# Weighing each step of a state-space scan by itself: 18 joined GpSimd instructions given up

## The chip, the cores and the metric

The kernel runs on all 8 cores of one Trainium2 chip. The batch has 32 sequences; each core computes 4 of them, one after the other, and no core talks to another. The metric is the device time in microseconds (us) of the slowest core. Three runs of the kernel before gave 490.62, 491.3 and 492.66 us (median 491.3). The engines are named as in the profile: PE is TensorE, DVE is VectorE, ACT is ScalarE, POOL is GpSimd, SP is SyncE, which issues most transfers.

## The reference, cut to what matters

For each sequence of 512 tokens by 256 features the result is `xn + x' + mamba(...) + ffn(...)`, where both branches read normalised input. The part that this case is about is the scan inside the Mamba branch (D_INNER 512, D_STATE 16):

```python
def step(h, inp):
    dt_t, B_t, C_t, u_t = inp
    dA = jnp.exp(dt_t[..., None] * A)
    h = h * dA + (dt_t * u_t)[..., None] * B_t[:, None, :]
    y = jnp.einsum('bdn,bn->bd', h, C_t)
    return (h, y)
```

Around it stand two layer norms, an input projection, a causal convolution of 4 taps, SiLU, a small projection to dt, B and C, softplus, a gate, an output projection, and a feed-forward branch of hidden size 768 with int32 weights. All of it is float32.

## The kernel before, in words

**Layout.** The 512 inner channels are 4 tiles of 128 partitions, the 512 tokens lie along the free dimension. The 16 states are taken in 8 pairs. A *step* is one tile with one pair of states, so a sequence has 4 x 8 = 32 steps and a core has 128; they are numbered here 0 to 127 in the order in which they run, step = 32 x sequence + 8 x tile + pair, with sequences, tiles and pairs counted from 0 (step 94 is sequence 2, tile 3, pair 6).

**One step** passes through four engines:

1. ACT makes the decay, exp(delta x A), twice 128 x 511 (L939), into a ring in SBUF or into the one PSUM buffer `decay_p`.
2. The *drive*, delta x u x B, 128 x 1024. `STEP_KINDS` says who makes it: DVE (L1105, kinds "s" and "d") or POOL (L1244, kind "p"; 46 of the 128 steps).
3. DVE scans (L1135): h = decay x h + drive along the tokens, 128 x 1024, into slot step % 8 of the ring `h`. For a step of kind "p" it waits until POOL's drive is made.
4. POOL *weighs* (L1231): h is multiplied in place by C, which stands broadcast in `BC`. Then PE adds h to the sum of its tile (L723, 8 transposing matmuls of 128 x 128 into `y_du`).

When a tile's 8 steps are summed, DVE gates the sum (`YGATE`, L1070). The ring `h` has 8 slots: a drive or a scan into a slot waits until PE has summed the step that held it 8 steps before. The slots of `BC` are refilled by DMA from `rows_out` as soon as the last step that reads them is weighed.

**Order.** Each engine runs its instructions in the order in which they are written; a wait holds up all behind it. What order that is comes from tables: four plans (`FIRST_PLAN` to `LAST_PLAN`, one a sequence) say before or after which step each other piece of work stands on each engine, and these pieces overlap two sequences: the norms, projections and convolution of a sequence run during the last third of the one before. `DRIVE_SPOTS` says after which step's slot each drive is made. On POOL the loop over the steps is: the drives due before this step, `weigh`, the drives due after it, and then the plan's pieces, which on POOL are `RSTD` (L1186, the power of -0.5 that the norms need) and most of the `DU` products (L1206, delta x u).

**Joining.** `WEIGH_JOINED` has a mark for each step. `weigh` at a step marked "j" issues nothing (it returns), and at the step after it issues one instruction over both slots of `h` and both slots of `BC`, 128 x 2048, which waits for the scan of the later step and adds 2 to the semaphore `weighted`. 18 steps are marked and valid: 4, 13, 30, 32, 38, 42, 44, 49, 67, 70, 78, 85, 92, 104, 106, 113, 121 and 123.

Of the kernel before, what the change touches and what calls it, by code (L numbers as in the profile page):

```python
# [210 lines left out]
def banks_of(pe_stages, plans):  # L211
# [41 lines left out]
]  # L253
POOL_CONV = [(0, 0)]
WEIGH_JOINED = [
    ["....j..j", ".....j..", ".......j", "......j."],
    ["j.....j.", "..j.j..j", ".j......", ".......j"],
    ["...j..j.", "......j.", ".....j.j", "....j..j"],
    ["........", "j.j.....", ".j......", ".j.j...."],
]  # L260


# [1053 lines left out]
```

## Time and profile before

| what | value |
|---|---|
| median of three runs | 491.3 us |
| the profiled execution, its own time | 489.23 us |
| span of its slowest core (core 3), first to last instruction | 487.4 us |
| PE busy | 454.7 us (93%) |
| DVE busy | 454.5 us (93%) |
| ACT busy | 370.9 us (76%) |
| POOL busy | 430.7 us (88%) |
| mean granted TensorE clock, cores 0 to 3 | 0.867 to 0.872 |
| mean granted TensorE clock, cores 4 to 7 | 0.927 to 0.989 |

The execution's own time holds 1.8 us outside the span (489.23 - 487.4). A busy share is a mean over the span; DVE and POOL have most of their idle time in the first 60 us, where the first sequence has nothing to overlap with, and in the last 10. In the rows below, times are from the span's start; "idle before" in square brackets is how long the engine did nothing before an instruction, and what by the profile ended it.

### The profile page before, as it was taken

To read this page: it belongs to the slowest core of one execution; us is meant where nothing else is said; L and a number is where in the kernel's file an instruction comes from. 1 tells how busy PE (TensorE), PEld (TensorE's weight loads), DVE (VectorE), ACT (ScalarE), POOL (GpSimd) and SP (SyncE) were. 2 spreads that over 40 slices of the span, in tenths; PEclk is the share of its full clock that TensorE was granted. 3 is DMA by queue.
4 is the path that set the end of the run, shared out by engine and by line. 5 is a ranking of instruction groups with operands and counts; after the bars stand their busy time and mean duration, and the time that the engine had idled before them with its cause. 6 is when DMAs were issued, how large, how long until landed. Compare 5 with 4: busy or idle time off the path is not lost.

```text
span 487.4 us, 6320 instructions; the slowest of 8 cores (481.0 to 487.4 us)
## 1 busy us (share of the span) xinstructions
PE 454.7 (93%) x2184; PEld 327.1 (67%) x2184; DVE 454.5 (93%) x362; ACT 370.9 (76%) x549; POOL 430.7 (88%) x185
## 2 busy tenths in 40 slices
PE   8989988999999998989799999999999898988886
PEld 7436756677568876476468876767657785646774
DVE  4768999899999999999999999999899999999994
ACT  3799999679997689599799679779898665675530
POOL 2307999999899999969899999999989999999991
PEclk9887886888888899999988888888888889899999
DMA  7678101001486511001278510100373902000001
GB/s 216 226 219 311 56 0 44 1 0 45 108 278 207 163 43 45 0 2 43 56 261 274 165 44 1 44 1 0 67 276 112 300 24 67 0 0 1 2 0 44
DMA packets 16800, 45.64 MB, mean 94 GB/s; under 512 B 1264, under 2 KB 11376, under 8 KB 12928
## 3 DMA queue, kind: packets, MB, share of 16 engines
q1 hardware_dynamic: 16480, 44.98, 29.5%
q8 instruction: 17, 0.28, 0.2%
q10 hardware_dynamic: 288, 0.26, 0.2%
q14 instruction: 15, 0.12, 0.1%
HBM read 39.99 MB, written 5.24 MB: 93 GB/s over the span
## 4 chain that ended last, share of the span: by engine, by line
POOL 34%; PE 31%; issue 13%; DVE 11%; ACT 8%; DMA 2%; POOLq 0%; DVEq 0%; ACTq 0%; SPq 0%
POOL h L1231 23%; POOL h L1244 8%; PE general L582 7%; DVE h L1135 7%; PE y_du L723 6%; PE general L589 6%; DVE drive L1105 3%; ACT L749 3%; PE general L611 2%; PE general L622 2%; ACT decay L939 2%; PE general L635 2%; PE y_du L703 2%; DMA BC<-rows_out 2%; ACT decay_p L939 1%
## 5 line engine op out<-in xcount | busy, mean ns | idle before, releaser
L1231 POOL TENSOR_TENSOR h<-h,BC 128x1024 f32<-128x1024 f32 (+1 forms) x110 | 296.0, 2715 | 9.9 <-DVE h L1135 9.5
L723 PEld LDWEIGHTS y_du<-eye,h 128*128 128x128 f32 x1024 | 129.9, 152 | 44.5 <-issue 22.1
L723 PE MATMUL y_du<-eye,h 128*128 128x128 f32 x1024 | 146.1, 296 | 13.8 <-POOL h L1231 11.4
L1135 DVE TENSOR_TENSOR_SCAN h<-decay,drive 128x1024 f32<-128x1024 f32 x66 | 150.2, 2276 | 2.3 <-issue 1.4
L1135 DVE TENSOR_TENSOR_SCAN h<-decay_p,h 128x1024 f32<-128x1024 f32 x60 | 136.4, 2274 | 2.8 <-POOL h L1244 1.4
L939 ACT ACTIVATE decay_p<-DELTA,negA 128x511 f32<-128x511 f32 x120 | 77.8, 681 | 34.1 <-DVE h L1135 33.7
L939 ACT ACTIVATE decay<-DELTA,negA 128x511 f32<-128x511 f32 x136 | 89.7, 711 | 0.7 <-DVE h L1135 0.6
L1105 DVE TENSOR_TENSOR drive<-y_du,BC 128x1024 f32<-128x1024 f32 x66 | 80.5, 1219 | 2.3 <-ACT y_du L889 1.5
L749 ACT ACT_TABLE_LOAD x50 | 64.2, 1283 | 2.5 <-PEq L1312 1.7
L1244 POOL TENSOR_TENSOR h<-YGT,BC 128x1024 f32<-128x1024 f32 x26 | 61.4, 2370 | 0.0
L582 PE MATMUL general<-XNT,W_u 128*128 128x512 f32 x96 | 51.3, 667 | 3.5 <-DVE HG L1038 3.3
L582 PE MATMUL general<-XNT,W_g 128*128 128x512 f32 x96 | 51.3, 672 | 1.0 <-ACT XN L742 1.0
L589 PE MATMUL general<-W_d,HG 128*128 128x256 f32 x192 | 51.0, 422 | 1.1 <-ACT YGT L742 0.9
L1244 POOL TENSOR_TENSOR h<-XC,BC 128x1024 f32<-128x1024 f32 x20 | 47.3, 2369 | 1.9 <-DMA BC<-rows_out 1.1
L589 PEld LDWEIGHTS general<-W_d,HG 128*128 128x128 f32 x192 | 39.8, 213 | 9.7 <-issue 2.6
L622 PE MATMUL general<-W_in,XHT 128*128 128x128 f32 x256 | 35.4, 301 | 0.8 <-DVE CPRE L1022 0.5
L622 PEld LDWEIGHTS general<-W_in,XHT 128*128 128x128 f32 x256 | 33.9, 215 | 3.1 <-issue 3.1
L1022 DVE SCALAR_TENSOR_TENSOR CPRE<-general,vecs,CPRE 128x511 f32<-128x511 f32 (+2 forms) x39 | 28.5, 744 | 6.3 <-ACT CPRE L806 5.4
L582 PEld LDWEIGHTS general<-XNT,W_u 128*128 128x128 f32 x96 | 18.6, 209 | 22.6 <-issue 16.2
L589 PE MATMUL general<-W_out,YGT 128*128 128x256 f32 x128 | 33.3, 412 | 0.3 <-ACT YGT L916 0.3
L582 PEld LDWEIGHTS general<-XNT,W_g 128*128 128x128 f32 x96 | 19.2, 215 | 19.8 <-issue 16.6
L611 PE MATMUL general<-XHT,W_in 128*128 128x512 f32 x56 | 29.3, 662 | 1.7 <-DVE CPRE L1022 1.1
(104 smaller groups left out, 450.4 us busy)
## 6 DMA issues: line engine op xcount, KB each, us to landing
BC<-rows_out SPq DMA_DIRECT2D x30, 1024.0 KB, 7.8
XHT<-out SPq DMA_DIRECT2D x4, 512.0 KB, 3.8
out<-XHT SPq DMA_DIRECT2D x8, 256.0 KB, 2.2
CPRE<-x SPq DMA_DIRECT2D x3, 512.0 KB, 11.1
out<-CPRE SPq DMA_DIRECT2D x3, 512.0 KB, 2.9
W_in<-w_in SPq DMA_DIRECT2D x2, 512.0 KB, 9.3
rows_out<-xp_rows SPq DMA_DIRECT2D x8, 128.0 KB, 3.6
HG<-w_gate SPq DMA_DIRECT2D x1, 768.0 KB, 8.8
```

The lines of the kernel that those rows point to most:

```text
L582: last = pe.matmul(bank[0:w.shape[-1], :], w, moving(c), start=(c == 0), stop=(c == tiles - 1))
L589: last = pe.matmul(bank[:, t * D:(t + 1) * D], moving(c)[:, (2 * half + t) * P:(2 * half + t + 1) * P], weight(c), start=(start and c == t ...
L611: last = pe.matmul(bank[:, :], W_in[:, c, i * P:(i + 1) * P], XHT[:, c, :], start=(c == 0), stop=(c == KD - 1))
L622: last = pe.matmul(bank[:, t * P:(t + 1) * P], XHT[:, c, t * P:(t + 1) * P], W_in[:, c, DI + i * P:DI + (i + 1) * P], start=(c == 0), stop ...
L723: last = pe.matmul(yT[:, t * P:(t + 1) * P], h[:, (STEPS * b + s) % H_RING, j, t * P:(t + 1) * P], eye[:, :], is_transpose=True, start=(pa ...
L749: act.preload_act_table_set(needed)
L939: last = nc.scalar.activation(place[:, j, 1:L], DELTA[:, tile, 1:L], ACT.Exp, scale=negA[:, tile, n:n + 1])
L1022: nc.vector.scalar_tensor_tensor(out=CPRE[:, i, j:L], in0=bank[:, 0:L - j], scalar=taps[:, i, K - 1 - j:K - j], in1=CPRE[:, i, j:L], op0=A ...
L1105: nc.vector.tensor_tensor(made, du_from.to_broadcast([P, 2, L]), b_from, ALU.mult).then_inc(drive_made, 1)
L1135: nc.vector.tensor_tensor_scan(h[:, g % H_RING, :, :].rearrange("p a b -> p (a b)"), decayed.rearrange("p a b -> p (a b)"), driven.rearran ...
L1231: nc.gpsimd.tensor_tensor(hs, hs, BC[:, n + 1 - steps:n + 1, 2:2 + states, :], ALU.mult).then_inc(weighted, steps)
L1244: nc.gpsimd.tensor_tensor(h[:, g % H_RING, :, :], du(tile).to_broadcast([P, 2, L]), BC[:, n, 0:2, :], ALU.mult).then_inc(pool_drive_made, 1)
```

## The change

The table of marks is emptied, so that `weigh` issues one 128 x 1024 instruction for each step (the last one, of step 127, is 128 x 512 as before):

```diff
 WEIGH_JOINED = [
-    ["....j..j", ".....j..", ".......j", "......j."],
-    ["j.....j.", "..j.j..j", ".j......", ".......j"],
-    ["...j..j.", "......j.", ".....j.j", "....j..j"],
-    ["........", "j.j.....", ".j......", ".j.j...."],
+    ["........", "........", "........", "........"],
+    ["........", "........", "........", "........"],
+    ["........", "........", "........", "........"],
+    ["........", "........", "........", "........"],
 ]
```

18 instructions of 128 x 2048 go and 36 of 128 x 1024 come. PE, DVE, ACT and SP have the same instructions in the same order as before. On POOL, the first of the two weighings now stands in the slot of its own step, which is ahead of whatever POOL does between the two steps. In 7 of the 18 places (steps 30, 32, 42, 85, 106, 121, 123) nothing stands between the two steps on POOL, and only the form changes. In 11 a drive, a `DU` or an `RSTD` stands between them and is now behind the first weighing; three of these are shown.

The start of the scan in sequence 0 on POOL. The run of `h<-h` ends before with step 3 and now with step 4; the two `h<-XC` are the drives of steps 6 and 10:

```order
 L1217 TENSOR_TENSOR CPRE<-CPRE,DELTA 128x509
 L1206 TENSOR_TENSOR XC<-DELTA,XC 128x512
-L1231 TENSOR_TENSOR h<-h,BC 128x1024 x4
+L1231 TENSOR_TENSOR h<-h,BC 128x1024 x5
 L1244 TENSOR_TENSOR h<-XC,BC 128x1024 x2
-L1231 TENSOR_TENSOR h<-h,BC 128x2048
+L1231 TENSOR_TENSOR h<-h,BC 128x1024
 L1186 TENSOR_TENSOR rstd<-norm_in,power 128x8
```

The weighing of step 4 has moved ahead of the two drives; that of step 5 is alone behind them.

The end of sequence 1's first tile on POOL, where the norms of sequence 2 are prepared (`rstd`) and `YGT<-DELTA,XC` is the product `DU` of sequence 1, tile 2:

```order
 L1244 TENSOR_TENSOR h<-XC,BC 128x1024
+L1231 TENSOR_TENSOR h<-h,BC 128x1024
 L1186 TENSOR_TENSOR rstd<-norm_in,power 128x8
 L1206 TENSOR_TENSOR YGT<-DELTA,XC 128x512
-L1231 TENSOR_TENSOR h<-h,BC 128x2048
+L1231 TENSOR_TENSOR h<-h,BC 128x1024 x3
+L1244 TENSOR_TENSOR h<-XC,BC 128x1024
```

The weighing of step 38 has moved ahead of `rstd` and of `DU`; the joined one (steps 38 and 39) is gone.

The end of sequence 2 on POOL; `XC<-DELTA,XC` is the `DU` of sequence 3, tile 0, and the `h<-YGT` and `h<-XC` behind it are the drives of step 94 (sequence 2) and step 97 (sequence 3):

```order
 L1206 TENSOR_TENSOR XC<-DELTA,XC 128x512
+L1231 TENSOR_TENSOR h<-h,BC 128x1024
 L1244 TENSOR_TENSOR h<-YGT,BC 128x1024
 L1244 TENSOR_TENSOR h<-XC,BC 128x1024
-L1231 TENSOR_TENSOR h<-h,BC 128x2048
-L1231 TENSOR_TENSOR h<-h,BC 128x1024 x3
+L1231 TENSOR_TENSOR h<-h,BC 128x1024 x4
```

The weighing of step 92 has moved ahead of the drives of steps 94 and 97; that of step 93 is the first of the four behind them.

## Rows read from the trace of the kernel before

**Rows 1.** The page: the span of the slowest core, core 3.

```profile
span 487.4 us, 6320 instructions; the slowest of 8 cores (481.0 to 487.4 us)
```

**Rows 2.** The page: busy time by engine; the chain that ended last, by engine.

```profile
PE 454.7 (93%) x2184; PEld 327.1 (67%) x2184; DVE 454.5 (93%) x362; ACT 370.9 (76%) x549; POOL 430.7 (88%) x185
...
POOL 34%; PE 31%; issue 13%; DVE 11%; ACT 8%; DMA 2%; POOLq 0%; DVEq 0%; ACTq 0%; SPq 0%
```

**Rows 3.** Windows: stretch, length, busy PE, PEld, DVE, ACT, POOL, clock, DMA share, GB/s.

```profile
60.00:175.00 115.00, 110.99 (x516) 81.81 (x514) 110.48 (x83) 96.41 (x143) 112.16 (x48) 0.80 0.29 90
275.00:375.00 100.00, 98.01 (x450) 69.24 (x448) 97.62 (x77) 83.61 (x126) 98.72 (x41) 0.81 0.19 61
```

**Rows 4.** Waits of PE: total us, times, longest us.

```profile
PE y_du L723 <- POOL h L1231: 11.4, 14, 2.1
```

**Rows 5.** POOL's instructions by line and form: busy us, mean ns, idle before.

```profile
L1231 POOL TENSOR_TENSOR h<-h,BC 128x1024 f32<-128x1024 f32 x91 | 213.6, 2368 | 4.8 <-DVE h L1135 4.6
L1231 POOL TENSOR_TENSOR h<-h,BC 128x2048 f32<-128x2048 f32 x18 | 81.7, 4545 | 5.0 <-DVE h L1135 4.9
```

**Rows 6.** POOL's timeline at the joined steps 67 and 68: start us, us, instruction.

```profile
279.17 4.54 POOL L1231 TENSOR_TENSOR h<-h,BC 128x2048 f32<-128x2048 f32 x1
283.66 1.65 POOL L1186 TENSOR_TENSOR rstd<-norm_in,power 128x8 f32<-128x8 f32 x1
```

**Rows 7.** Timeline of the start of the scan, 49 to 88 us.

```profile
49.61 4.68 POOL L1244 TENSOR_TENSOR h<-XC,BC 128x1024 f32<-128x1024 f32 x2
...
52.19 2.26 DVE L1135 TENSOR_TENSOR_SCAN h<-decay_p,h 128x1024 f32<-128x1024 f32 x1
...
56.92 0.38 DVE L982 BATCH_NORM_AGGREGATE moments<-stats 128x2 f32<-128x6 f32 x4
...
59.28 0.29 ACT L760 ACTIVATE norm_in<-moments,norm_bias 128x4 f32<-128x4 f32 x1
...
77.79 2.29 DVE L1135 TENSOR_TENSOR_SCAN h<-decay,drive 128x1024 f32<-128x1024 f32 x1 [1.07 <-issue]
...
87.23 4.55 DVE L1022 SCALAR_TENSOR_TENSOR CPRE<-general,vecs,CPRE 128x511 f32<-128x511 f32 x6 [1.38 <-ACT CPRE L806]
```

**Rows 8.** Timeline of the turn to sequence 2, 173 to 204 us.

```profile
173.03 1.65 POOL L1186 TENSOR_TENSOR rstd<-norm_in,power 128x8 f32<-128x8 f32 x1
...
174.72 0.21 ACT L766 ACTIVATE neg_rstd<-rstd 128x8 f32<-128x8 f32 x1 [1.12 <-POOL rstd L1186]
...
187.24 0.67 DVE L1070 TENSOR_TENSOR YGT<-y_du,Z 128x512 f32<-128x512 f32 x1
...
192.44 2.36 POOL L1244 TENSOR_TENSOR h<-XC,BC 128x1024 f32<-128x1024 f32 x1
...
196.91 2.26 DVE L1135 TENSOR_TENSOR_SCAN h<-decay_p,h 128x1024 f32<-128x1024 f32 x1
...
203.95 2.29 DVE L1135 TENSOR_TENSOR_SCAN h<-decay_p,h 128x1024 f32<-128x1024 f32 x1 [0.34 <-POOL h L1244]
```

**Rows 9.** Timeline of the turn to sequence 3, 359 to 383 us.

```profile
359.94 2.28 DVE L1135 TENSOR_TENSOR_SCAN h<-decay_p,h 128x1024 f32<-128x1024 f32 x1
...
362.96 1.28 POOL L1206 TENSOR_TENSOR XC<-DELTA,XC 128x512 f32<-128x512 f32 x1 [1.08 <-ACT direct L899]
...
364.19 2.38 POOL L1244 TENSOR_TENSOR h<-YGT,BC 128x1024 f32<-128x1024 f32 x1
...
366.51 2.37 POOL L1244 TENSOR_TENSOR h<-XC,BC 128x1024 f32<-128x1024 f32 x1
366.62 2.27 DVE L1135 TENSOR_TENSOR_SCAN h<-decay_p,h 128x1024 f32<-128x1024 f32 x1
...
369.37 0.69 DVE L1038 TENSOR_TENSOR HG<-general,HG 128x512 f32<-128x512 f32 x1 [0.47 <-PE general L582]
...
381.44 2.36 POOL L1244 TENSOR_TENSOR h<-XC,BC 128x1024 f32<-128x1024 f32 x1 [1.11 <-DMA BC<-rows_out]
...
382.50 2.29 DVE L1135 TENSOR_TENSOR_SCAN h<-decay_p,h 128x1024 f32<-128x1024 f32 x1 [0.37 <-issue]
```

## The prediction

> **What bounds the kernel now.** I read the spans first: all eight cores lie between 481.0 and 487.4 us, and the page shows the slowest, core 3 [rows 1]. Then the page: PE and DVE are busy 93% of the span and POOL 88%, and the chain that ended last runs through POOL for 34% of the span, PE for 31% and DVE for 11% [rows 2]. That suggests that POOL's work is time. The windows say it more carefully: between 60 and 175 us PE is busy 110.99 of 115 us, DVE 110.48 and POOL 112.16; between 275 and 375 us PE 98.01 of 100, DVE 97.62, POOL 98.72 [rows 3]. Three engines are full at once, so the question for every added or moved piece is whether it makes one of the others stand still. DVE is the one to watch. It has the scans, which everything follows, and in the second stretch it stands idle for 2.4 us in all; what makes DVE wait once behind the first 100 us is almost never won back. A busy POOL is no proof that POOL decides, since it can run some us behind the scans with DVE never waiting for it. What DVE needs of POOL are the 46 drives; PE needs the weighed h, and DVE needs PE's sums only 8 steps later.
>
> **The form.** A joined weighing takes 4545 ns, a single one 2368 ns, so each of the 18 splits adds 2 x 2368 - 4545 = 191 ns, 3.4 us in all [rows 5]. The rows overlap a little: from the start of a joined one to the start of what follows are 283.66 - 279.17 = 4.49 us [rows 6], and from one 128 x 1024 to the next 366.51 - 364.19 = 2.32 us [rows 9]. By starts a split costs 2 x 2.32 - 4.49 = 0.15 us, 2.7 us in all, and I take this, since it is what the next instruction has to wait. POOL stands idle before the weighings for 4.8 + 5.0 = 9.8 us, waiting for scans [rows 5]: each such wait wipes out what POOL had fallen behind. So I count 0 of the 2.7 us as time. Bounds: 0 and 2.7, the latter if POOL's backlog is never wiped out.
>
> The trace gives 2.7 us by starts and 3.4 us by durations. The Trainium skill ("Perfetto Trace Analysis", section "GPSIMD Engine Instruction") says to time GpSimd by the spacing of starts and not by the reported duration; by that rule the upper bound is 2.7, by the other it would be 3.4, and the sum is the same as this term stands at 0.
>
> **Order, sequence 0.** The weighing of step 4 now runs ahead of the drives of steps 6 and 10. These two start at 49.61 and take 4.68 us together, so the first ends at about 51.95, and the scan of step 6 starts at 52.19 [rows 7]. Pushed by 2.32 us, the drive ends at about 54.3 and DVE stalls for 2.1 us. Behind it stand the statistics for the norms of sequence 1, done at 57.30 (56.92 + 0.38), which ACT takes at 59.28 [rows 7]: there are 2.0 us of room, so that ACT, POOL's `rstd` and PE go on as before. DVE itself has idle time that others end: 1.07 us before 77.79 and 1.38 us before 87.23 [rows 7], together 2.45, more than 2.1. So 0, with 2.1 as the upper bound if the late scans hold up ACT's decays, which wait for them.
>
> **Order, the turn to sequence 2.** The weighing of step 38 runs ahead of `rstd`, so this starts 2.32 us later than 173.03; ACT had already waited 1.12 us for it [rows 8] and now waits 3.4. Behind it are the norms, PE's transposes, the projection and the convolution of sequence 2, and PE's sums of steps 38 and 39, which DVE's gate at 187.24 needs. DVE follows its work without a gap up to the scan of step 48, which waits 0.34 us for POOL's drive [rows 8]. I expect ACT and PE to take up most of the 2.32 us in their small gaps over some 15 us, the gate to be about 0.5 us late, and 0.34 of this to vanish in that wait: 0.2 us, between 0 and 2.3. The drive of step 47, pushed behind the weighing of step 44, ended at 192.44 + 2.36 = 194.80 and was needed at 196.91, so 2.11 us of room meet 2.32 us [rows 8]: 0.2 us that the same wait swallows. The drive of step 48 comes no later, as the splits of 38, 42 and 44 (3 x 0.15 us) are paid by a short wait of POOL before its `DU`, which the moved weighing now fills.
>
> **Order, the turn to sequence 3.** This is the term that decides. The scan of step 92 ends at 362.22, so its weighing is not ready while POOL waits for ACT, and it comes right behind the `DU` that starts at 362.96. Before, the drive of step 94 stood there, from 364.19 to 366.57, and its scan started at 366.62, 0.05 us after it [rows 9]. Now the weighing takes that place, the drive runs from 366.51 to 368.89, and the scan starts at about 368.94: DVE stalls for 2.3 us. Of this it gets back what it waited next for others, 0.47 us before 369.37 (PE) and 0.37 us before 382.50 [rows 9], where ACT was late. That leaves 2.32 - 0.84 = 1.5 us. I see no larger gap of DVE behind it, so they stay to the end. Bounds 1.1 (one more gap of 0.34 us on an output half is used) and 2.3 (nothing is given back). POOL gains here: its wait of 1.11 us for the transfer into `BC` [rows 9] goes, as the slot of step 92 comes free 7 us sooner. That is no time, as the scans are then what POOL waits for.
>
> **The other 15 places.** For steps 13, 67, 70, 78 and 113 the drive that is pushed by 2.32 us was made, when I count scans and drives along the timeline, well over 2.32 us before its scan, and for 104 it is a `DU` that nobody is waiting for. At step 49 POOL comes out ahead, since it weighed nothing while it waited for the scan of step 50. 0 each. On the end: the last weighings follow the last scans closely, before and after.
>
> **Sum.** 0 + 0 + 0.2 + 1.5 = 1.7 us, of which the 0.2 may be used up by waits of DVE for ACT later on; I take 1.5. The profiled execution took 489.23 us, so 490.7; it stands 2.1 us under the median of the runs shown, and from the median 491.3 I get 492.8 us.
>
> **Rivals.** (A) *POOL decides throughout*, as the chain with its 34% says [rows 2]: then every split costs its 0.15 us and the stall comes on top, 2.7 + 1.5 = 4.2, 495.5 us; half of the splits paid would give 2.9, 494.2. Against it: POOL's 9.8 us of waiting for scans. (B) *The late `rstd` comes through.* ACT is 84% busy in both stretches and PE 97 to 98% [rows 3]; if their gaps are too small, the projections, and DVE's convolution with them, are late by 1.5 to 2.3 us: 1.5 + 1.5 to 2.3 = 3.0 to 3.8, 494.3 to 495.1. For it: ACT was already waiting there. (C) *PE gains more than DVE loses.* PE waited 11.4 us in 14 waits for weighings [rows 4], and 18 steps now come 2.2 us sooner. If this brings ACT forward so that the `DU` at 362.96, for which POOL waited 1.08 us [rows 9], starts that much sooner, and saves DVE the 2.4 us of gaps in 275 to 375 us [rows 3], the stall is more than paid: 2.3 - 1.1 - 2.4 = -1.2; with the like in the stretch before 275 us, -2.7, 488.6 us. It decides from the point at which ACT's chain ahead of that `DU` starts with a sum on PE. Against it: DVE's gaps end on ACT's table loads and not on PE. (D) *Nothing to be seen*: the stall at step 94 is taken up as that at step 6 is, 0 to 0.5 us, 491.5 us.
>
> [...]
>
> **How the numbers follow.** The forecast as worked out has 50%, with its own range of 491.9 to 493.7; A 17%, B 15%, C 7%, D 11%. About 0.5%, 2.5 us, is what a measurement can tell from no change, so slower means over 493.8. A and B are mostly above it and a tenth of the forecast's own cases are: 0.32. Faster by over 0.5% is most of C: 0.06. The rest is 0.62. The range takes in the forecast, D, and most of A and B: 490.6 to 495.4.
>
> **What would show it.** Right: the scan of step 94 in the profile after starts as its drive ends, with an idle time of about 2.3 us before it and "<- POOL h L1244" behind; the wait for `BC` near 381 us is gone; the scan of step 6 has an idle time of about 2.1 us, and the gaps before 77.79 and 87.23 are gone; POOL's busy time is 3.4 us more and DVE's the same. Wrong: no wait at step 94; a wait of DVE for ACT's `CPRE` near 199 us (B); waits of DVE for POOL in many places between 275 and 345 us (A); idle time of DVE below that of before (C).

## The result, and the profile after

The changed kernel takes 493.04 us (median of 19 runs, 492.6 to 497.17) and the kernel before 491.1 us (19 runs beside them). The medians differ by 1.94 us. The ratio over all runs is 1.0054, which is 2.65 us, with a 95% interval of 1.0042 to 1.0067 (2.1 to 3.3 us). So the kernel is slower, clear of the noise; whether by more than the 2.5 us that I had called the bound is not decided, since the interval takes this in. 492.8 us had been forecast, with "no change" as the likeliest verdict.

The slowest core after is core 5, but its granted clock had been 0.927 before and is 0.860 after, so I compare core 3, which had nearly the same in both (0.867 and 0.863). Two cores of the profile after:

```profile
core 3: 490.4 us, clock 0.863
core 5: 492.2 us, clock 0.860
```

Core 3 goes from 487.4 to 490.4 us, 3.0 us more. By its busy times the work has hardly changed [rows 2]:

```profile
PE 456.7 (93%) x2184; PEld 329.2 (67%) x2184; DVE 454.4 (93%) x362; ACT 371.4 (76%) x549; POOL 433.1 (88%) x203
```

The weighing by itself, among POOL's instructions of core 3 by line and form (busy us, mean ns, idle before):

```profile
L1231 POOL TENSOR_TENSOR h<-h,BC 128x1024 f32<-128x1024 f32 x127 | 298.0, 2373 | 12.4 <-DVE h L1135 12.2
```

It had two forms before [rows 5], now one. POOL is busy for 2.4 us more (433.1 - 430.7), DVE for as much as before, and POOL now waits 12.4 us for scans where it had waited 9.8. So POOL is not where the time went. DVE's timeline shows it, first at the start of the scan (start us, us, instruction, idle before; the group at 86.24 is cut by the end of the window), then at the turn to sequence 2, then at the turn to sequence 3:

```profile
54.36 2.29 DVE L1135 TENSOR_TENSOR_SCAN h<-decay_p,h 128x1024 f32<-128x1024 f32 x1 [2.05 <-POOL h L1244]
...
78.26 2.29 DVE L1135 TENSOR_TENSOR_SCAN h<-decay,drive 128x1024 f32<-128x1024 f32 x1
...
86.24 3.73 DVE L1022 SCALAR_TENSOR_TENSOR CPRE<-general,vecs,CPRE 128x511 f32<-128x511 f32 x5
...
186.54 0.69 DVE L1070 TENSOR_TENSOR YGT<-y_du,Z 128x512 f32<-128x512 f32 x1 [0.29 <-PE y_du L723]
...
203.21 2.28 DVE L1135 TENSOR_TENSOR_SCAN h<-decay_p,h 128x1024 f32<-128x1024 f32 x1
...
368.95 2.29 DVE L1135 TENSOR_TENSOR_SCAN h<-decay_p,h 128x1024 f32<-128x1024 f32 x1 [2.22 <-POOL h L1244]
371.16 0.67 DVE L1038 TENSOR_TENSOR HG<-general,HG 128x512 f32<-128x512 f32 x1
...
385.48 2.29 DVE L1135 TENSOR_TENSOR_SCAN h<-decay_p,h 128x1024 f32<-128x1024 f32 x1 [1.58 <-issue]
```

Laid beside rows 7 to 9, each start is a reading of how late DVE is. Step 6: 54.36 against 52.19, 2.2 us late, after an idle time of 2.05 us. Step 13: 78.26 against 77.79, 0.5 us. The convolution behind it: 86.24 against 87.23, now 1.0 us early, as the waits of 1.07 and 1.38 us are gone. The scan of step 48: 203.21 against 203.95, still early. The scan of step 93 starts at 363.87 where it had started at 363.84: on this core all that came before has come to nothing. Then step 94: 368.95 against 366.62, 2.3 us late. The 0.47 us before the product at 371 are given back. But step 98 is at 385.48 against 382.50: 3.0 us late, and the idle time before it, which I had expected to shrink from 0.37 to 0, is 1.58. It stays at 3.0 to the end. POOL's timeline at the turn is as forecast:

```profile
363.00 1.27 POOL L1206 TENSOR_TENSOR XC<-DELTA,XC 128x512 f32<-128x512 f32 x1 [1.10 <-ACT direct L899]
364.23 2.38 POOL L1231 TENSOR_TENSOR h<-h,BC 128x1024 f32<-128x1024 f32 x1
366.55 2.37 POOL L1244 TENSOR_TENSOR h<-YGT,BC 128x1024 f32<-128x1024 f32 x1
...
381.27 2.37 POOL L1244 TENSOR_TENSOR h<-XC,BC 128x1024 f32<-128x1024 f32 x1
```

The drive of step 94 stands one weighing later, ends at 368.92, and the scan starts 0.03 us after it. The drive at 381.27 no longer waits for `BC`. What makes step 98 late stands on PE and ACT (core 3 again, start us, us, instruction, idle before):

```profile
372.07 4.56 PE L589 MATMUL general<-W_d,HG 128*128 128x256 f32 x12 [1.66 <-DVE HG L1038]
...
382.08 0.69 ACT L874 ACTIVATE DELTA<-general,vecs 128x512 f32<-128x512 f32 x1 [2.56 <-PE general L582]
382.79 1.28 ACT L749 ACT_TABLE_LOAD   x1
384.09 1.30 ACT L939 ACTIVATE decay_p<-DELTA,negA 128x511 f32<-128x511 f32 x2
```

Two windows of the same core (stretch, length, busy PE, PEld, DVE, ACT, POOL, clock, DMA share, GB/s):

```profile
367.00:371.00 4.00, 3.41 (x8) 1.20 (x6) 2.05 (x1) 3.97 (x6) 4.00 (x2) 0.81 0.77 270
...
374.00:377.00 3.00, 3.00 (x10) 2.33 (x9) 2.93 (x3) 2.79 (x4) 3.00 (x2) 0.51 0.71 180
```

DVE's late product (371.16) is what PE's down projection needs, so PE stands idle for 1.66 us. After that its granted clock is 0.51 between 374 and 377 us, 1.2 GHz, where it was 0.81 before the gap, and the 12 matmuls take 4.56 us. In the kernel before the same 12 ran without a wait (its timeline, PE):

```profile
370.31 3.41 PE L589 MATMUL general<-W_d,HG 128*128 128x256 f32 x12
```

and at 0.81 (its window, same columns):

```profile
370.00:374.00 4.00, 4.00 (x17) 3.14 (x17) 3.93 (x4) 3.92 (x6) 4.00 (x2) 0.81 0.00 0
```

4.56 - 3.41 = 1.15 us more, behind 1.76 us of later start (372.07 against 370.31). The projection of delta behind it on PE, and with it ACT's softplus (382.08), its table load and the decay of step 98 (384.09), are late by as much, and the scan of step 98 waits.

This second part is not on every core. Core 0 of the same execution has the same stall (2.19 us before step 94) and the same idle PE, but its clock does not fall. Its PE, its window at 374 us, and its scan of step 98:

```profile
373.10 3.41 PE L589 MATMUL general<-W_d,HG 128*128 128x256 f32 x12 [1.64 <-DVE HG L1038]
...
374.00:377.00 3.00, 3.00 (x16) 2.58 (x15) 2.94 (x2) 2.96 (x4) 3.00 (x3) 0.81 0.00 0
...
385.29 2.29 DVE L1135 TENSOR_TENSOR_SCAN h<-decay_p,h 128x1024 f32<-128x1024 f32 x1 [0.37 <-issue]
```

The wait before step 98 is 0.37 us there, as it was before the change. Cores 1 and 4 are like core 0. Cores 2 and 5 are like core 3 (4.49 to 4.56 us for the 12 matmuls, 1.58 us before step 98). Cores 6 and 7, at a higher clock before their wait, have 1.59 and 0.24. From the scan of step 93 to that of step 98 the kernel before takes 18.66 us on core 3; after, it is 20.4 us on cores 0, 1 and 4 and 21.6 us on cores 2, 3 and 5: 1.7 us more without the fall of the clock, 2.9 with it.

### The profile page after: what moved, and what is told of

The parts are those of the page before. It is cut to its first block, busy times and chain, and to the rows that moved or that the text cites. A ratio compares the mean times of both kernels' runs of the same rounds, so it can differ in the third digit from the quotient of the medians.

```text
span 492.2 us, 6325 instructions; the slowest of 8 cores (488.2 to 492.2 us)
## 1 busy us (share of the span) xinstructions
PE 459.1 (93%) x2184; PEld 330.9 (67%) x2184; DVE 454.6 (92%) x362; ACT 371.1 (75%) x549; POOL 433.3 (88%) x203
## 4 chain that ended last, share of the span: by engine, by line
POOL 37%; PE 26%; issue 16%; DVE 10%; ACT 8%; DMA 1%; POOLq 0%; SPq 0%; DVEq 0%; ACTq 0%
POOL h L1231 25%; POOL h L1244 9%; PE y_du L723 6%; PE general L582 6%; PE general L589 6%; DVE h L1135 5%; PE general L611 3%; DVE drive L1105 2%; ACT decay L939 2%; PE general L622 2%; DVE CPRE L1022 1%; PE general L635 1%; POOL XC L1206 1%; POOL YGT L1206 1%; ACT decay_p L939 1%
## 5 line engine op out<-in xcount | busy, mean ns | idle before, releaser
L1231 POOL TENSOR_TENSOR h<-h,BC 128x1024 f32<-128x1024 f32 x128 | 299.2, 2362 | 12.9 <-DVE h L1135 12.7
L723 PEld LDWEIGHTS y_du<-eye,h 128*128 128x128 f32 x1024 | 132.3, 153 | 34.2 <-issue 24.1
L582 PE MATMUL general<-XNT,W_g 128*128 128x512 f32 x96 | 52.3, 680 | 3.8 <-DVE XHT L1077 2.3
L582 PE MATMUL general<-XNT,W_u 128*128 128x512 f32 x96 | 52.4, 679 | 3.2 <-DVE HG L1038 3.0
L589 PE MATMUL general<-W_d,HG 128*128 128x256 f32 x192 | 52.0, 428 | 2.3 <-DVE HG L1038 1.6
```

The source lines that it names most:

```text
L582: last = pe.matmul(bank[0:w.shape[-1], :], w, moving(c), start=(c == 0), stop=(c == tiles - 1))
L589: last = pe.matmul(bank[:, t * D:(t + 1) * D], moving(c)[:, (2 * half + t) * P:(2 * half + t + 1) * P], weight(c), start=(start and c == t ...
L723: last = pe.matmul(yT[:, t * P:(t + 1) * P], h[:, (STEPS * b + s) % H_RING, j, t * P:(t + 1) * P], eye[:, :], is_transpose=True, start=(pa ...
L1231: nc.gpsimd.tensor_tensor(hs, hs, BC[:, n + 1 - steps:n + 1, 2:2 + states, :], ALU.mult).then_inc(weighted, steps)
```

## The experiments

The experiments ran on three chips, four on each, and the chips' granted clocks differed: the first four profiles stood at 0.96 to 0.98 on all cores, the second four mostly at 0.86 to 0.87, the last four were mixed. Each ratio is against runs of the kernel before on the same chip. Theory S: the order is what costs, and the stall at step 94 is the whole difference. Theory C, formed after the first four: the loss is a sum of stalls of DVE, some of which a slow TensorE covers. Rival A: POOL's extra instructions are the price.

**e1_join92.**

```diff
-    ["........", "........", "........", "........"],
+    ["........", "........", "........", "....j..."],
```

(third row of the table of the changed kernel)

> The changed kernel, with the one joined weighing of steps 92 and 93 put back (17 splits are kept). Theory S (the stall of the scan of step 94 makes the whole difference): back to the kernel before or slightly under it, -1.0 to +0.3 us; no idle time of DVE before the scan of step 94 and at most 0.5 us before that of step 98. Rival A (POOL's extra instructions are the price): 17/18 of the loss stays, +2.2 to +2.6 us.

1.0057, interval 1.0038 to 1.0075. Theory S missed. The stall at step 94 is gone, as it should be, and yet the loss is there. The profile (core 3) says where most of it is: the stall at step 6 is as in the changed kernel, but here nothing took it up. DVE's waits before steps 13 and the convolution, which did so at the lower clock, do not exist:

```profile
55.04 2.29 DVE L1135 TENSOR_TENSOR_SCAN h<-decay_p,h 128x1024 f32<-128x1024 f32 x1 [2.06 <-POOL h L1244]
```

Its window behind that:

```profile
60.00:90.00 30.00, 22.14 (x122) 15.51 (x121) 29.65 (x23) 28.00 (x51) 29.16 (x14) 0.94 0.05 18
```

DVE is busy 29.65 of these 30 us at a clock of 0.94. The kernel before has, in the window of the first profile:

```profile
60.00:90.00 30.00, 25.99 (x119) 18.48 (x118) 26.72 (x18) 27.33 (x49) 29.39 (x13) 0.74 0.05 18
```

26.72 us, at 0.74: 3.3 us of waiting, for ACT and PE, and in this lay the 2.45 us of cover that my prediction counted on. Core 7 of the same execution of the kernel before, at 1.00, has no such waiting:

```profile
60.00:90.00 30.00, 21.91 (x122) 14.62 (x121) 29.66 (x21) 26.61 (x47) 30.00 (x13) 1.00 0.05 18
```

Step 6 is not all of it. From the scan of step 32 to that of step 48, the turn to sequence 2, e1 takes 56.8 to 57.8 us over its eight cores, and e2 below, which has the old order there, 56.1 us on all eight of the same chip. So what was moved there cost 0.7 to 1.7 us at this clock (e5 below has the late `RSTD` alone).

**e2_split92.** The kernel before, with one mark taken away.

```diff
-    ["...j..j.", "......j.", ".....j.j", "....j..j"],
+    ["...j..j.", "......j.", ".....j..", "........"],
```

(The marks on the last pair of a tile are not valid in either.)

> The kernel before, with only the joined weighing of steps 92 and 93 split. Theory S: the whole loss, +2.3 to +3.2 us, with an idle time of DVE of 2.2 us before the scan of step 94 and of 1.2 to 1.6 us before that of step 98. Rival A: 1/18 of it, +0.1 to +0.3 us.

1.0052, interval 1.0032 to 1.0072. One split of 18 costs here what all 18 cost in the first measurement. DVE's idle time before step 94 is 1.98 to 2.00 us on every core. That before step 98 is 1.63 us on core 3 and 1.75 on core 5, 0.47 on three cores, and none on cores 0, 1 and 2, where PE had stood idle for 3.5 to 3.6 us and its clock was 1.00 behind that all the same.

**e3_drive94_first.** All 18 splits, one drive earlier.

```diff
-    ... [18.5, 23, 20.5, 26, 25.5, 28, 28, 30.5]],
+    ... [18.5, 23, 20.5, 26, 25.5, 28, 27.5, 30.5]],
```

> The changed kernel with all 18 splits, but POOL makes the drive of step 94 ahead of the weighing of step 92 (its entry in DRIVE_SPOTS is 27.5 in place of 28). It tells the order from the form. Theory S (the order is what costs): -1.0 to +0.3 us against the kernel before, no idle time of DVE before the scan of step 94. Rival A (the form, 18 more instructions, costs): +2.3 to +2.7 us as in the changed kernel.

1.0037, interval 1.0018 to 1.0055. There is no wait at steps 94 and 98, so the order and not the form made those; but theory S had put the ratio at 1.0006 at most. What is left are the same 2.05 us before step 6 as in e1, and the same longer turn to sequence 2 (56.8 to 57.6 us).

**e4_extra_before94.** The kernel before, all joins kept.

```diff
+                if g == 94:
+                    wait_filled(pool, 'Z', 3, 3)
+                    pool.wait_ge(late_weights_in, 32)
+                    nc.gpsimd.tensor_tensor(W_in[:, 0, :], W_out..., W_out..., ALU.mult)
                 nc.gpsimd.tensor_tensor(h[:, g % H_RING, :, :], du(tile)...
```

> The kernel before with all its joined weighings; one POOL product of 128 x 1024, whose result nobody uses, is put ahead of the drive of step 94. Theory S: a push of the drive by 2.3 us is all that it takes, +2.3 to +3.2 us, with the same two idle times of DVE (2.2 us before the scan of step 94, 1.2 to 1.6 us before that of step 98), perhaps 0.3 us more as POOL's work grows by a whole instruction. Rival A: one more instruction of 2.3 us in a POOL that has some 10 us of waiting costs 0 to +0.5 us.

1.0055, interval 1.0034 to 1.0076. A push of the drive of step 94 is all that it takes. The product took 1.89 us here, and the stall is 1.52 us:

```profile
366.37 2.29 DVE L1135 TENSOR_TENSOR_SCAN h<-decay_p,h 128x1024 f32<-128x1024 f32 x1 [1.52 <-POOL h L1248]
...
381.58 2.29 DVE L1135 TENSOR_TENSOR_SCAN h<-decay_p,h 128x1024 f32<-128x1024 f32 x1 [0.27 <-issue]
```

The second idle time is 0.27 us on this core, at most 0.48 on any, and not 1.2 to 1.6: that part of the expectation missed. So the second wait is not a fixed consequence of the first, and the loss does not need it.

**e11_changed** and **e12_changed_again.** The changed kernel itself, on the second and the third chip.

> The changed kernel itself, here on a chip whose granted TensorE clock may be near 0.97 as in the four runs before. Theory C (the loss is a sum of stalls of DVE, and a high clock of TensorE takes away the cover of the one at step 6): at a clock near 0.97 a stall of 2.05 us before the scan of step 6 that nothing takes up, 0.3 to 1.2 us before DVE's gate near 187 us, 2.0 before step 94 and 1.6 before step 98, +5.5 to +6.5 us; at a clock near 0.87 the +2.6 us of the first measurement. Theory S (step 94 is the whole difference): +2.6 us at either clock. Rival A (POOL's extra instructions): +2.6 us at either clock.

1.0063, interval 1.0039 to 1.0087, at clocks of 0.860 to 0.870: the first measurement again, as every theory said for this clock. Only cores 0 and 6 have the second wait (1.58 us); the six others, the slowest two among them, have 0.36 to 0.37.

> The changed kernel beside the three others of this chip. At a clock near 0.97, theory C: +5.5 to +6.5 us; at one near 0.87, +2.5 to +3.1 us. Theory S and rival A: +2.6 us at either.

1.0058, interval 1.0037 to 1.0079. The chip was mixed (0.866 to 0.972), and the slowest cores were those at the lower clocks. No chip stood at 0.97 throughout, so the time of the slowest core does not test the +5.5 to +6.5 us of theory C. The single cores do, in part: the 20 core spans at 0.96 or more in these six executions have a median of 488.8 us, and the 98 such spans of the kernel before on this chip 483.2, 5.6 us less; at 0.86 to 0.87 it is 490.7 against 487.4, 3.3 us. On the chip of e11 the same comparison gives 487.9 against 482.7 (8 and 32 spans) and 490.0 against 487.7: 5.2 us and 2.3.

**e6_split4.** Only the mark of step 4 is taken away (`"....j..j"` becomes `"........"` in the first row).

> The kernel before with only the joined weighing of steps 4 and 5 split. Theory C: the stall of 2.05 us before the scan of step 6 stays in full at a clock near 0.97, +1.5 to +2.2 us, and 0 to +0.5 us at a clock near 0.87. Rival A and theory S: 0 to +0.3 us at either.

0.9999, interval 0.9979 to 1.0019, at a clock of 0.866 to 0.873 on six cores. The stall is there and is free: on core 0,

```profile
54.64 2.29 DVE L1135 TENSOR_TENSOR_SCAN h<-decay_p,h 128x1024 f32<-128x1024 f32 x1 [2.04 <-POOL h L1244]
...
87.46 4.54 DVE L1022 SCALAR_TENSOR_TENSOR CPRE<-general,vecs,CPRE 128x511 f32<-128x511 f32 x6 [0.86 <-ACT CPRE L806]
```

DVE still has to wait for ACT at 87 us. The cores at the high clock settle theory C for step 6 within these two kernels on one chip: at 0.96 or more the core spans have a median of 484.9 us (20) against 482.7 in the kernel before (32), 2.2 us more, with an interval of about 1 to 2.8; at 0.86 to 0.87 it is 488.0 against 487.7. The stall costs its length where the clock is high and nothing where it is low. The slowest core is one at the low clock, so the metric does not see it.

**e7_split15.** Marks are kept for steps 4, 38 and 92 alone.

> The kernel before with the other 15 joined weighings split and only those of steps 4, 38 and 92 kept. Theory C: none of the 15 has anything urgent behind its first weighing, -0.8 to +0.5 us. Rival A: 15/18 of the extra work of POOL and so most of the loss, +2.2 us or more.

1.001, interval 0.999 to 1.003. 15 splits cost nothing that can be told from the noise.

**e8_dummies.** 18 small products more, nothing moved.

```diff
+                if steps == 2:
+                    nc.gpsimd.tensor_tensor(spare_out[:, sum(joined[:g]) - 1, :], power[:, 0, :], power[:, 0, :], ALU.mult)
```

> The kernel before with all its joined weighings, and behind each of the 18 one more GpSimd product of 128 x 4, which writes a tile that nobody reads. It adds to POOL 18 times about 0.15 to 0.25 us, as the 18 splits do, and moves nothing. Theory C: -0.3 to +0.5 us. Rival A (POOL's work decides): +2.5 to +4.5 us.

1.0002, interval 0.9979 to 1.0025. Each took 213 ns, 3.8 us in all, somewhat more than the splits add:

```profile
L1234 POOL TENSOR_TENSOR spare_out<-power 128x4 f32<-128x4 f32 x18 | 3.8, 213 | 0.0
```

Rival A had put this at +2.5 us or more, a ratio of 1.005. It falls; a price of up to 1.2 us is not excluded.

**e5_split38.** Only the mark of step 38 is taken away.

> The kernel before with only the joined weighing of steps 38 and 39 split, so that RSTD of sequence 2 comes 2.3 us later. Theory C: a wait of DVE of 0.3 to 1.2 us before its gate near 187 us, part of which vanishes in the wait before the scan of step 48; 0 to +0.7 us at a clock near 0.87, +0.3 to +1.2 us near 0.97. Rival B (the late RSTD comes through): +1.5 to +2.3 us.

0.9984, interval 0.9965 to 1.0002. For the slowest core, `RSTD` 2.3 us later is free, and rival B falls. At the high clock it is not quite free: steps 32 to 48 take 56.5 to 57.2 us on the six cores at 0.975 to 0.986, against 56.1 on cores 6 and 7 of the kernel before (0.979 and 0.989), and on the two at 0.92 56.5 and 56.6 against 56.7.

**e10_orders_kept.** All 18 splits, and the three urgent pieces first.

```diff
-    [[-1, 0, 1.5, 2.5, 3, 4.5, 4, 6], ...
+    [[-1, 0, 1.5, 2.5, 3, 4.5, 3.5, 6], ...
-    ... [18.5, 23, 20.5, 26, 25.5, 28, 28, 30.5]],
+    ... [18.5, 23, 20.5, 26, 25.5, 28, 27.5, 30.5]],
-    ("RSTD", 0): (None, None, None, -25.9),
+    ("RSTD", 0): (None, None, None, -26.1),
```

> The changed kernel with all 18 splits, and POOL does what was urgent first: the drive of step 6 ahead of the weighing of step 4, the drive of step 94 ahead of that of step 92 (entries of DRIVE_SPOTS 3.5 in place of 4, 27.5 in place of 28), and RSTD of sequence 2 ahead of the weighing of step 38 (-26.1 in place of -25.9). Theory C: the loss is gone, -1.0 to +0.5 us, with no idle time of DVE before the scans of steps 6 and 94. Rival A: the form is as in the changed kernel, +2.6 us or more.

0.9986, interval 0.9968 to 1.0004, beside the 1.0063 of the changed kernel on the same chip. With the same 128 weighings the loss is gone; it is as fast as the kernel before, and not measurably faster. So at this clock the whole loss is order.

**e9_up5_first.** The changed kernel, DVE's product ahead of the scan of step 94.

```diff
-    ("UP", 5): (28.4, None, 30.3, None),
+    ("UP", 5): (28.4, None, 29.9, None),
```

> The changed kernel, but DVE's product of the feed-forward branch that stood behind the scan of step 94 (stage UP 5 of sequence 2, line 1038) is put ahead of it, into the time in which DVE waits for POOL's drive (30.3 becomes 29.9). It tests how the second idle time, before the scan of step 98, follows from the first. Theory: the late product made PE's down projection and with it softplus and the decay of step 98 late on ACT; so the idle time before step 98 falls from 1.6 to 0 to 0.5 us, that before step 94 grows or stays within 0.7 us, and the kernel is 0.5 to 1.5 us faster than the changed one. Rival: the second idle time has another source (POOL's weighings or the transfers into BC) and stays at 1.6 us, and so does the time.

1.0079, interval 1.0051 to 1.0108, beside 1.0058 (1.0037 to 1.0079) of the changed kernel on the same chip: not faster. The intended part happened, PE's 12 matmuls run without a wait. Yet step 98 waits as long as ever on the slowest core (core 6):

```profile
370.15 3.41 PE L589 MATMUL general<-W_d,HG 128*128 128x256 f32 x12
...
377.22 0.97 PE L664 MATMUL general<-eye,YGT 128*128 128x128 f32 x4 [2.08 <-ACT DELTA L874]
...
385.83 2.29 DVE L1135 TENSOR_TENSOR_SCAN h<-decay_p,h 128x1024 f32<-128x1024 f32 x1 [1.65 <-ACT decay_p L939]
```

Its window behind PE's idle time:

```profile
377.00:380.00 3.00, 2.78 (x14) 2.81 (x15) 3.00 (x2) 0.67 (x2) 1.77 (x2) 0.54 1.02 382
```

My story of one path, DVE's product to PE to ACT, falls. There is a second path beside it: ACT's copy into `y_du` waits for DVE's drive, and behind it on ACT stand the decays and the softplus for which PE's transposes wait. With the first path cleared, PE stood idle on the second, 2.08 us, and again its clock was 0.54 just after, where it was 0.81 before. What the two have in common is the idle PE and the halved clock. Core 5 agrees with that: PE stood idle there for 3.58 us, its clock was 1.00 behind it, and step 98 did not wait.

## Why the prediction was right, and where it was not

The time (492.8 forecast, 493.04 measured) and the direction are right. That the two times lie so close is in part luck: 1.5 us had been added to a median of 491.3, and the difference measured is 1.9 us by medians and 2.65 by the ratio. Of its steps:

- **The form**, 0 us with a bound of 2.7: right within the noise. e7, e8 and e10 each show it. By starts the extra work was put at 2.7 us; POOL's busy time grew by 2.4. The sign for it that I named, 3.4 us more of busy time, was too high.
- **Sequence 0**, 0 us with 2.1 as the bound: the stall is 2.05 us (2.1 forecast) and is taken up, at this clock. The step lacked a condition: the cover is a wait for a slow TensorE and what hangs on it, and in e1, e3 and the cores of e6 at the high clock it is not there. I had read the clock of the stretch and not asked what the stretch would look like at the other.
- **The turn to sequence 2**, 0.2 us: right in size and in kind, at this clock. DVE's gate waited 0.29 us (0.5 forecast), the 0.34 us before step 48 are gone, and e5 shows no cost for the slowest core. At 0.96 and more it was 0.4 to 1.7 us (e1, e3, e5).
- **The turn to sequence 3**, 1.5 us: the term that was mis-sized. The stall is 2.22 us (2.3 forecast) and 0.47 us came back at once. From there I subtracted 0.37 us for step 98, which came back on no core, and held that nothing else was coming. On cores 0, 1 and 4 that held, and the term is 1.7 us. On cores 2, 3 and 5 step 98 waited 1.58 us, and the term is 2.9: the stall of DVE made PE idle for 1.65 us, and PE came back at half its clock. The upper bound that I gave this term, 2.3, assumed that a stall can at most be kept in full; it can grow.
- **The verdict**: 0.62 on no change, 0.32 on slower. By the medians (1.9 us) it is no change, by the ratio (2.65 us) slower, and the interval of the ratio (2.1 to 3.3 us) lies on both sides of the bound of 2.5. The mis-sized term is what brings it there.
- **Rivals.** A and B fell (e8, e5). C's premise came true, since PE's waits for weighings, 11.4 us before [rows 4], are 1.7 us in 3 waits on core 3, and POOL lost its wait for `BC`; and DVE was for a time 1.0 us ahead. Some of that is again the clock: between 60 and 90 us it was 0.74 before. By step 93 nothing was left of it: DVE waited 0.22 us before 305.21 and 0.55 us, for ACT's `decay_p`, before 309.31, where it had waited for nothing.

What the runs show of the second wait: in the changed kernel (first measurement, e11, e12) it is 1.5 to 1.8 us on the cores where the 12 matmuls took 4.48 us or more, and 0.2 to 0.4 where they took 3.41 to 4.30. So it goes with how much of this work PE does at the low clock, and not with the idle time alone, which was the same on cores with it and without it: about 1.65 us on those at 0.81, 3.5 on those at 1.00. What is not settled is why the clock falls, or stays low for longer, on one core and not on another after the same wait; no run here varies that by itself.

## What to carry to other kernels

When a change splits or joins instructions on a full engine, look first at what it moves past what: here 18 more instructions cost nothing that could be measured, and at the lower clock a single piece of work pushed ahead of one drive with 0.05 us to spare cost all of it. Where a stall is declared to be covered, name the clock at which the cover exists, and look at cores at either clock, since the slowest core may hide it. And do not bound a stall of the leading engine by its own length: follow it to the engines that it starves.

## What the runs showed of the hardware that I had not expected

A short idle time of TensorE can cost more than itself, but need not. After 1.65 us without matmuls (the changed kernel, cores 2, 3 and 5) its granted clock went from 0.81 to 0.51 on core 3, 1.2 GHz, and 12 matmuls took 4.5 to 4.6 instead of 3.41 us; after the same 1.65 us on cores 0, 1 and 4 it stayed at 0.81. In e2 it stayed at 1.00 on three cores after 3.5 us and more, and fell to about 0.5 on others after the same. The Trainium skill ("TensorE: Matmul & The Clock Gate", section "HAM oscillation — how this bites in real kernels") tells of a kernel whose PE waits for data again and again and starts every next tile at the low clock. The trace agrees that such a turn happens, but here it came on three of the six cores at 0.87 and not every time. And a GpSimd product of 128 x 1024 is not always 2.37 us: the one in e4, with the same tile as both inputs, took 1.89 us.
